# A decoder layer's attention prologue in another order: shared keys first, group 1 behind the first maxima, the token sort moved ahead

### Which function is being tuned?

```python
q = x @ Wqa @ Wqb                     # 16 heads of 32 plain + 64 rotated values
ckv = x @ Wkva                        # 128 compressed values + 64 rotated, shared by all heads
kv = compressed_kv @ Wkvb             # keys (32) and values (32) of each head
qf = concat(q_nope, rope(q_pe)); kf = concat(k_nope, rope(k_pe))
probs = softmax(mask(qf @ kf.T / sqrt(96)))
x = x + (probs @ v) @ Wo
# expert by token id, 4 experts:
expert_ids = minimum(clip(token_ids, 0, 24999) // 6250, 3)
y = (silu(h @ W[e].T) * (h @ W[e].T)) @ W[e].T   # W is ctx_2048 in all three places
x = x + y
# gated experts: the two best of 8 by sigmoid(logits), and a shared expert
x = x + shared + routed
```

### Which lines change?

It reorders the start of the attention block. The first batch's tokens come in three loads (tile 0, tile 1, tiles 2 and 3), and the statistics wait for each; the inverse root is taken in two halves. The row of ones is written by GpSimd instead of VectorE. The shared rotated keys are projected before the queries and sent first; group 0 is projected as E, O, ckv, K, N, then the values, and group 1 comes behind the maxima and shifts of group 0. The sort's matmuls write into the sums bank in the prologue, and VectorE does the sort there. The weights `wo` are split ahead of group 1's rotation. In step 0 the maxima of group 1 start three fills later and end behind `values(0, 2)`, and the shifts behind `values(0, 3)`. The steps after it keep their order.

```diff
-        self.order += [("qa", 0), ("E", 0), ("O", 0), ("N", 0), ("ckv", 0), ("K", 0), ("kpe", 0)]
-        self.order += [(kind, 1) for kind in "EONK"] + [("NEG", 0)] + [("V", 0, t) for t in range(TB)]
+        self.order += [("kpe", 0), ("qa", 0), ("E", 0), ("O", 0), ("ckv", 0), ("K", 0), ("N", 0)]
+        self.order += [("V", 0, t) for t in range(TB)] + [("NEG", 0)] + [(kind, 1) for kind in "EONK"]
...
-        if n == 0:
-            names.append(("sort",))
...
+            def shared_keys(k):
+                sp.wait_ge(s_kpe, k // NG + 1)
+                first = (k % 2) * GROUP
+                sp.dma_start(KT[0:ROPE, first:first + GROUP, :],
+                             kps.unsqueeze(1).to_broadcast([ROPE, GROUP, SEQ])).then_inc(s_kp[k % 2], 16)
+
             def operands(k):
 
+                if k < 2:
+                    shared_keys(k)
                 sp.wait_ge(s_rope, 2 * k + 2)
                 spread(QT[0:HALF, :, :], rot[:, 0, :], k)
                 spread(QT[HALF:ROPE, :, :], rot[:, 1, :], k)
-                sp.wait_ge(s_ts, pj.count["K", k])
+                sp.wait_ge(s_ts, max(pj.count["K", k], pj.count["N", k]))
                 spread(QT[ROPE:QK, :, :], nst[:, :], k)
                 spread(KT[ROPE:QK, :, :], kst[:, :], k)
-                if k % NG < 2:
-                    sp.wait_ge(s_kpe, k // NG + 1)
-                    first = (k % 2) * GROUP
-                    sp.dma_start(KT[0:ROPE, first:first + GROUP, :],
-                                 kps.unsqueeze(1).to_broadcast([ROPE, GROUP, SEQ])).then_inc(s_kp[k % 2], 16)
+                if k >= 2 and k % NG < 2:
+                    shared_keys(k)
...
-            inverse_root(0, mv1, var1, rstd1, s_mv1, s_p1, s_rs1)
+            for i in range(2):
+                part = slice(2 * i, 2 * i + 2)
+                pool.wait_ge(s_mv1, 2 * i + 2)
+                g.tensor_tensor(out=var1[:, part], in0=mv1[:, part, 1], in1=epsc[:, part], op=ALU.add).then_inc(s_p1, 1)
+                pool.wait_ge(s_p1, i + 1)
+                g.tensor_tensor(out=rstd1[:, part], in0=var1[:, part], in1=half[:, part], op=ALU.pow).then_inc(s_rs1, 1)
+            pool.wait_ge(s_rs1, 2)
+            g.memset(KT[QROW:QROW + 1, :, :], 1.0).then_inc(s_row, 1)
+            pool.wait_ge(s_row, 1)
             g.memset(pad[:, :], 0.0).then_inc(s_pad, 1)
             pool.wait_ge(s_pad, 1)
             g.iota(pad[:, DIM:DIM + 1].bitcast(I32), [[0, 1]], base=TOKENS, channel_multiplier=1).then_inc(s_pad, 1)
+            kpe_sum(0)
             rope_sums(0)
-            kpe_sum(0)
-            rope_sums(1)
             pool.wait_ge(s_pad, 2)
             clear_first(pool, keep, pad)
+            split_wo()
+            rope_sums(1)
             inverse_root(1, mv1, var1, rstd1, s_mv1, s_p1, s_rs1)
-            split_wo()
...
             def place_tokens(do):
-                ps = tile("sort")
-                sort.on_vector(v, do, ps, keep.pos_b[:, :], keep.ex_b[:, :])
-                dve.sem_inc(s_tv, 1)
+                dve.wait_ge(s_counted, 1)
+                sort.on_vector(v, do, SUM, keep.pos_b[:, :], keep.ex_b[:, :])
                 dve.sem_inc(s_sorted, 1)
...
             def ln1_stats(b):
-                dve.wait_ge(s_x[b], 16)
+                if b > 0:
+                    dve.wait_ge(s_x[b], 16)
                 for t in range(TB):
+                    if b == 0 and t < 3:
+                        dve.wait_ge(s_x0[t], 16)
                     v.bn_stats(st1[:, t, :], rows(b, t)).then_inc(s_c1, 1)
                 for t in range(TB):
                     dve.wait_ge(s_c1, b * TB + t + 1)
                     v.bn_aggr(mv1[:, t, :], st1[:, t, :]).then_inc(s_mv1, 1)
 
             def ln1_norm(b):
-                dve.wait_ge(s_rs1, b + 1)
+                dve.wait_ge(s_rs1, b + 2 if b > 0 else 1)
                 if b > 0:
                     dve.wait_ge(s_pj, pj.index["xT", b - 1, DC - 1] + 1)
                 for t in range(TB):
+                    if b == 0 and t == 2:
+                        dve.wait_ge(s_rs1, 2)
                     v.tensor_scalar(out=xn1[:, t, :], in0=rows(b, t), scalar1=mv1[:, t, 0:1], scalar2=rstd1[:, t:t + 1],
                                     op0=ALU.subtract, op1=ALU.mult).then_inc(s_xn, 1)
...
-            v.memset(KT[QROW:QROW + 1, :, :], 1.0).then_inc(s_row, 1)
+            do = Chain(dve, s_chain)
             ln1_stats(0)
             ln1_norm(0)
             copy_odd("xT", 0, xT)
+            pick_tokens(do)
             dve.wait_ge(s_wp, 16 * 6)
+            rope_kpe(0)
             rope_E(0)
             rope_O(0)
-            rope_kpe(0)
+            place_tokens(do)
+            copy_odd("V", 0, V)
+            dve.wait_ge(s_cst, 9)
+            for f in range(NF):
+                neg_max(0, f)
             rope_E(1)
             rope_O(1)
             ln1_stats(1)
-            dve.wait_ge(s_cst, 9)
-            for f in range(NF):
-                neg_max(0, f)
-            copy_odd("V", 0, V)
-            do = Chain(dve, s_chain)
             for n in range(GROUPS):
                 b, gi = divmod(n, NG)
                 k, m, w = n + 2, n + 1, n - 1
                 fresh_values = gi == 0 and n > 0
                 if k < GROUPS:
                     rope_E(k)
+                if n == 0:
+                    rope_O(k)
...
-                    if f == 1 and k < GROUPS:
+                    if f == 1 and 0 < n < GROUPS - 2:
...
-                if n == 0:
-                    pick_tokens(do)
-                    ln1_norm(1)
-                    place_tokens(do)
-                if gi == 0 and n > 0 and b + 1 < BATCH:
+                if gi == 0 and b + 1 < BATCH:
...
@@ -634,14 +649,14 @@
             copy_tile(xT[:, 0, :], "xT", 0, 0)
             copy_tile(xT[:, 2, :], "xT", 0, 2)
             copy_tile(qaT[:, :], "qa", 0)
-            queries(0)
             copy_tile(cT[:, :], "ckv", 0)
             keys(0)
+            queries(0)
+            copy_tile(V[:, 0, :], "V", 0, 0)
+            copy_tile(V[:, 2, :], "V", 0, 2)
+            maxima(0)
             queries(1)
             keys(1)
-            maxima(0)
-            copy_tile(V[:, 0, :], "V", 0, 0)
-            copy_tile(V[:, 2, :], "V", 0, 2)
...
             pe.wait_ge(s_cst, 8)
             xT_tiles(0)
             pe.wait_ge(s_wa, 16 * 2)
+            kpe(0)
             qa(0)
+            pe.wait_ge(s_pick, 1)
+            sort.on_tensor(te, SUM).then_inc(s_counted, 1)
             pe.wait_ge(s_wp, 16 * 6)
-            for kind in "EON":
-                query(kind, 0)
+            query("E", 0)
+            query("O", 0)
             ckv(0)
             key(0)
-            kpe(0)
-            for kind in "EON":
-                query(kind, 1)
-            key(1)
+            query("N", 0)
+            for t in range(TB):
+                values_tile(0, t)
             pe.wait_ge(s_row, 1)
             for f in range(NF):
                 maxima(0, f)
             shifts(0)
-            for t in range(TB):
-                values_tile(0, t)
+            for kind in "EON":
+                query(kind, 1)
+            key(1)
...
+                late = 3 if n == 0 else 0
...
-                if follow:
-                    maxima(m, 0)
+                if follow and 0 >= late:
+                    maxima(m, 0 - late)
...
-                    maxima(m, 1)
+                if follow and 1 >= late:
+                    maxima(m, 1 - late)
                 if project:
...
-                if follow:
+                if follow and 6 >= late:
+                    maxima(m, 6 - late)
+                scores(n, 8)
+                if follow and 7 >= late:
+                    maxima(m, 7 - late)
+                scores(n, 9)
+                if follow and 8 >= late:
+                    maxima(m, 8 - late)
+                scores(n, 10)
+                if n == 0:
                     maxima(m, 6)
-                scores(n, 8)
-                if follow:
-                    maxima(m, 7)
-                scores(n, 9)
-                if follow:
-                    maxima(m, 8)
-                scores(n, 10)
+                    pe.wait_ge(s_sorted, 1)
                 values(n, 0)
                 if follow:
-                    maxima(m, 9)
+                    maxima(m, 9 - 2 * (n == 0))
                 first_sums(n)
                 if follow:
...
-                if follow:
+                if n == 0:
+                    maxima(m, 9)
+                elif follow:
                     shifts(m)
...
                 if n == 0:
-                    ps = tile("sort")
-                    pe.wait_ge(s_pick, 1)
-                    sort.on_tensor(te, ps).then_inc(s_pj, 1)
+                    maxima(m, 10)
...
+                if n == 0:
+                    shifts(m)
...
-            sp.dma_start(keep.x1[:, 0:TB, :], ext["x"].rearrange("(t p) d -> p t d", p=P)[:, 0:TB, :]).then_inc(keep.s_x0, 16)
```

(3 more changed lines are left out.)

### Where does the old version spend its time?

One profiled execution on the slowest core, in us unless ns is written; L12 is line 12 of the kernel. 1 busy time (PEld: TensorE's weight loads), 2 busy tenths in 40 slices (PEclk: granted clock), 3 DMA queues, 4 the chain that ended last, 5 costly groups with the idle time before them and its releaser, 6 DMA issues. The chain is left out here.

```text
span 1102.2 us, 14495 instructions
## 1 busy us (share of the span) xinstructions
PE 961.8 (87%) x3938; PEld 515.1 (47%) x3939; DVE 476.7 (43%) x1250; ACT 314.2 (29%) x596; POOL 377.0 (34%) x353
## 2 busy tenths in 40 slices
PE   4798998899898998999279998399888999999993
PEld 2344454455445553454168887134333444444441
DVE  4556565766767664674722332463552000000000
ACT  1033232323333332333323332133111232332321
POOL 2543344455644363448400000430352223233231
PEclk9798999999999998999679999599998999999997
DMA  7732444334522254553023332352574454554542
GB/s 295 168 85 65 81 87 62 68 71 90 129 59 62 54 128 88 116 144 110 35 95 133 120 129 90 92 166 96 185 268 169 103 95 88 100 87 95 91 80 38
DMA packets 50813, 118.93 MB, mean 108 GB/s; under 512 B 6160, under 2 KB 6160, under 8 KB 48976
## 3 DMA queue, kind: packets, MB, share of 16 engines
q1 hardware_dynamic: 28336, 63.97, 24.8%
q0 software_dynamic: 11216, 29.76, 12.2%
q10 hardware_dynamic: 11216, 24.65, 6.1%
HBM read 47.18 MB, written 50.07 MB: 88 GB/s over the span
## 5 line engine op out<-in xcount | busy, mean ns | idle before, releaser
L784 PE MATMUL scoresT<-QT,KT 97*128 97x128 f32 (+3 forms) x512 | 170.5, 441 | 16.8 <-DMA QT<-negs 14.3
L603 ACT ACTIVATE PT<-scoresT 128x512 f32<-128x512 f32 (+1 forms) x176 | 98.1, 559 | 181.5 <-PE scoresT L786 171.4
L1198 PE MATMUL c_H<-w,c_xT 128*128 x312 | 143.6, 603 | 0.9 <-issue 0.2
L457 DVE CUSTOM_DVE_ANT_0 maxima<-maxima,masked 128x128 f32<-128x128 f32 (+3 forms) x256 | 121.4, 506 | 51.1 <-PE maxima L761 49.4
L1253 DVE TENSOR_TENSOR c_a<-c_H,c_sil 128x256 f32<-128x256 f32 x51 | 21.6, 424 | 224.4 <-ACT c_sil L1234 224.4
L784 PEld LDWEIGHTS scoresT<-QT,KT 97*128 97x128 f32 x512 | 86.2, 192 | 57.1 <-issue 30.4
L1198 PE MATMUL c_Y<-w,c_aT 128*128 (+1 forms) x204 | 96.2, 594 | 1.8 <-ACT c_aT L1240 0.9
L761 PE MATMUL maxima<-KT,QT 96*128 96x128 f32 (+3 forms) x256 | 90.2, 406 | 1.6 <-DVE negmax L457 1.3
L1198 PEld LDWEIGHTS c_H<-w,c_xT 128*128 128x128 f32 x312 | 56.1, 189 | 62.5 <-issue 61.5
L270 POOL TENSOR_TENSOR rot<-rot 128x512 f32<-128x512 f32 x16 | 20.3, 1270 | 167.6 <-DVE rot L438 167.6
L1624 POOL DMA_INDIRECT out<-c_y,tokens_cur x39 | 61.3, 1572 | 39.0 <-POOL tokens_cur L1620 32.6
(11 more groups left out here) (229 smaller groups left out, 1601.2 us busy)
## 6 DMA issues: line engine op xcount, KB each, us to landing
xn<-xs_c SPq DMA_DIRECT2D x39, 288.0 KB, 3.4
xs_c<-pad ACTq DMA_DIRECT2D x36, 288.0 KB, 2.5
QT<-rot SPq DMA_DIRECT2D x32, 256.0 KB, 5.0
w<-in_w SPq DMA_DIRECT2D x8, 1024.0 KB, 5.6
xn<-xs_b SPq DMA_DIRECT2D x19, 256.0 KB, 2.6
ys_b<-xn ACTq DMA_DIRECT2D x19, 256.0 KB, 2.1
xs_b<-pad ACTq DMA_DIRECT2D x18, 256.0 KB, 2.6
w<-in_w SPq DMA_DIRECT2D x9, 512.0 KB, 3.5
```

Of the source, the lines that this page charges most:

```text
L457: last = v.tensor_tensor_reduce(out=part, in0=part, in1=masked[:, SEQ - w:], scale=1.0, scalar=LOWEST, op0=ALU.add, op1=ALU.max, accum_out ...
L603: a.activation(PT[j][:, heads[0]:heads[-1] + 1, :], ST[i % 2][:, 0:len(heads) * w].rearrange("p (h q) -> p h q", q=w), ACT.Exp).then_inc(s ...
L784: te.matmul(ps[:, x * w:(x + 1) * w], KT[0:QROW + 1, slot, j * P:(j + 1) * P], QT[0:QROW + 1, slot, j * P:], start=(x == 0), stop=False)
L1198: last = self.nc.tensor.matmul(out, l, r, start=(c == 0 and n == 0), stop=(c == chunks - 1 and n == len(terms) - 1))
```

### How long did it take before?

| quantity | value |
|---|---|
| median of 3 runs | 1109.02 us (1104.52 to 1109.18) |
| profiled execution, its own time | 1103.95 us |
| span of that execution | 1102.2 us |
| PE busy (TensorE matmul) | 961.8 us, 87% |
| DVE busy (VectorE) | 476.7 us, 43% |
| POOL busy (GpSimd) | 377.0 us, 34% |
| ACT busy (ScalarE) | 314.2 us, 29% |
| PE busy from 0 to 10, 10 to 20, 20 to 30, 30 to 40 us | 0.00, 5.26, 8.56, 6.98 us |
| PE busy from 40 to 50, 50 to 60, 60 to 70, 70 to 80 us | 7.71, 8.87, 9.94, 9.81 us |
| PE busy from 80 to 90, 90 to 100 us | 4.35, 10.00 us |
| granted clock of PE from 40 to 50, 50 to 60 us | 0.60, 0.54 of full speed |

### What was predicted before the run?

The first 92 us were taken as bound by a hand-over chain and VectorE's sort, not engine throughput. 3.5 + 4.4 - 2.4 gave about 5.5 us, with 1 more likely from the shorter start: 1102.5 us, range 1097 to 1106.5.

### What happened to the run time?

The edit cost 0.95% of the run time.

The changed kernel is slower: 1118.07 us median of 6 runs (1115.18 to 1121.02), against 1107.93 us for the kernel before in the same 6 rounds. The ratio is 1.0095, with a 95% interval from 1.0071 to 1.012. The profiled execution of the changed kernel took 1118.11 us, with a span of 1116.4 us.

What follows compares the result with a forecast made beforehand.

Steps and rivals of the forecast that it cites:

- The norm 2.6 us earlier, since the memset leaves VectorE's queue: Start of the kernel: without that memset and with smaller first loads, statistics start near 5 us, norm near 9; 2.6 won.
- Queries 1 us later, keys 1 us earlier, for the rotated keys that all heads share come first: First projections: eight shared-key matmuls of 3.6 us go ahead of the queries; queries about 1 us later, keys 1 earlier.
- First maxima near 40 us: Before step 0: with group 1 moved behind the maxima, the first keys' spread lands near 40 and maxima start there; 3.5 won.
- Scores near 57 us, the value tiles hidden and group 1's projections in their place: Before step 0: value tiles' 5.66 us hidden, group 1's eight matmuls replace them at similar price; scores near 57, not 60.5.
- 4.4 us from the sort that leaves step 0: End of step 0: waits of 1.55 and 3.59 us go, about 1 us remains; 4.4 us won with the two matmuls.
- Group 1's spreads 2.4 us late: Step 0: group 1's spreads land near 65, some 2.4 us after the delayed maxima want them; a loss.
- The strongest way to slower: Step 0: group 1's rotation lands 8 us later than reckoned, stalls the step, about 1112 us; slower overall given 0.05.

### Why was the prediction wrong?

The change was forecast to save about 6.5 us (1102.5) and cost about 10 (1118.07, ratio 1.0095). In the terms of its sum: the first row maxima were put 3.5 us earlier and came 2.8 us later, for GpSimd's work beside VectorE's was priced at nothing (with that work held back they came 2.5 us earlier); and the operands of group 1 were put 2.4 us late, and TensorE waited 5.26 us for them and then worked at half the clock. (Group 0 and group 1 are the first two groups of four heads; step 0 works on the scores of group 0 and the maxima of group 1.) Two causes of similar size carry the outcome, and each was shown by taking it away:

- **Operands of group 1 that land late in step 0.** The spreads are the DMA transfers that lay a group's queries and keys over the partitions. With group 1 projected ahead of the first maxima again, and step 0 in its old order, the kernel took 1112.61 us, 5.5 us less.
- **GpSimd's work on top of VectorE's at the start, and beside the first spreads.** With the memset, the clears and the split of the output weights held back, it took 1111.53 us, 6.5 us less.

With both taken away, and group 1 rotated ahead of the clears, it took 1105.40 us. That is 12.7 us less than the changed kernel, where the two parts add up to 12.0, and a ratio of 0.9988 (0.9962 to 1.0014) to the kernel before.

The traces put like sizes on the two. Against the kernel before, the negated maxima of group 2 (ScalarE) came 8.1 us later in the changed kernel (120.46 against 112.39), 3.2 later with group 1 ahead (115.55), 2.5 later with GpSimd's work held back (114.84), and 3.2 earlier with both taken away and group 1 rotated early (109.23): 4.9, 5.6 and 11.2 us less. Of these last 3.2 us, 1.8 were left at group 15 (499.58 against 501.38), and the median was 2 us below that of the kernel before (1105.40 against 1107.35), which the interval does not tell from no gain. So even without the two costs, the forecast 6.5 us are not there.

Step by step:

- *The norm 2.6 us earlier, since the memset leaves VectorE's queue.* The start was right: the norm began at 9.45 us instead of 11.56. The end was wrong. The memset went to GpSimd, where it ran from 10.61 to 14.12, and the third of the four norm instructions lasted from 10.59 to 14.40; the transposes began at 15.35 instead of 13.86. With the memset held back the norm took 2.14 us and the transposes began at 11.76. The Trainium skill, "SBUF — State Buffer", section "Who interferes with whom", states that a VectorE tensor_scalar in its two-port mode and a GpSimd instruction shut each other out, for they share a pair of ports. The times agree: that norm instruction took 3.81 us and ended 0.28 us behind the memset; in which mode it ran the trace doesn't show.
- *Queries 1 us later, keys 1 us earlier, for the rotated keys that all heads share come first.* The queries came 4.55 us later (27.57 against 23.02), 1.1 of them from the projections' later start (19.70 against 18.58) and 3.4 from the shared keys' eight matmuls, which the prediction had reckoned at 3.6 and hoped to win back with the norm; and the spread of the first keys was issued 4.15 us later (37.72 against 33.57).
- *First maxima near 40 us.* They began at 46.36. The last spread landed 8.0 us after its issue, with the clears on the way at the same time; with the clears held back it took 6.3. The other gate was VectorE: the sort's 57-wide compare, 0.22 us before, took 5.32 us beside the split, and TensorE waited 6.06 us for the bank that VectorE should have emptied. With clears and split held back the maxima began at 43.69, with the memset held back as well at 41.08. This step failed: the sort was moved to where VectorE was idle, but GpSimd was not, and the sum priced it at nothing. The split and the clears were held back together; the times point at the split for the compare, which ended at 43.21, just behind the third of the split's four subtracts (43.13). The same section states that a VectorE instruction with two inputs in SBUF contends with a GpSimd instruction that reads SBUF, and calls the shared ports an exclusive lock. Here the wait was longer than any one instruction: none of the split's instructions took over 1.26 us, and the compare waited through several that followed each other without a gap.
- *Scores near 57 us, the value tiles hidden and group 1's projections in their place.* Group 1's projections did cost about what the value tiles had: from the first shifts to the first scores it took 6.8 us (57.36 to 64.13), before 6.3 (54.22 to 60.52). The value tiles were not hidden, for their last two matmuls waited as said. The scores were 3.6 us late, 2.8 of them from the maxima.
- *4.4 us from the sort that leaves step 0.* The waits did go: the transposes of batch 1 waited 0.30 and 0.24 us instead of 0.52 and 3.59, and the 1.55 us ahead of the counting matmuls left step 0 with them.
- *Group 1's spreads 2.4 us late.* This step failed too. TensorE waited 5.26 us, and the sum missed two things. The one landing that the prediction read, 6.0 us, is that of a spread of the first keys that followed the first two of its group by 4 us. Four spreads in a row took longer to land: here 10.1 us from the first issue to the last landing (65.72, and 8.2 us behind 67.61), and as long in the kernel before, where group 2's were issued from 76.60 on and the last landed 8.3 us behind 78.49. Nor was the clock counted: behind the idle 5.1 us TensorE was granted 0.50 from 75.8 to 86.5 us, 1.2 GHz instead of 2.4, and the pairs of scores over 384 columns took 1.48 us instead of the 0.81 they take at full clock. Step 0 lasted 36.2 us; with group 1 ahead of the first maxima, 28.5; in the kernel before, with the sort in it, 30.7.

The strongest way to slower had been named: group 1's rotation and spreads 8 us later than reckoned. They landed at 75.8 instead of 65, and the price named, about 1112, was too low. The split of the weights did not delay that rotation, as had been feared (it ended at 44.35, and the rotation waited until 63.19 for VectorE): the late start did, and the longer landing.

How much late operands cost is seen best in two kernels that differ only in GpSimd's order. With group 1's rotation behind the held-back split TensorE waited 5.81 us in step 0 and the kernel took 1114.47 us (ratio 1.0063); with the rotation ahead of the clears the wait was gone and it took 1105.40 (0.9988), although its scores had started 2.2 us later.

Left open: the memset alone gave 1111.15 us, and the clears and the split alone 1112.56, more together than both at once, and the runs of each spread over 7 to 10 us. How the 6.5 us divide between them isn't settled by the times. In the traces the negated maxima of group 2 came 1.4 us earlier than in the changed kernel with the memset held back alone (119.11), 5.1 with the clears and the split (115.37) and 5.6 with all of it (114.84), so most is the clears' and the split's. But the trace with the memset held back alone is that of the slowest of its ten runs, and the median of the ten is 6.9 us below the changed kernel's, which that 1.4 doesn't explain.

### What carries over to other kernels?

Before work is moved onto an engine that is idle, or into a stretch where it is, look at what VectorE and GpSimd do in the same microseconds: a memset that left VectorE's queue for GpSimd's still stretched the norm from 2.1 to 5.75 us. Work that is put off must be followed to the place where its result is wanted, through every transfer on the way; take the landing time from a group issued in the same way, not from a spread whose neighbours went out well ahead of it. A wait of TensorE costs more than its length when the clock falls behind it: here 5.1 us idle were followed by 10.7 us at a granted clock of 0.50.

### What did the runs show that was not expected?

A tiny VectorE instruction can wait for a run of GpSimd instructions: 57 values per partition took 5.32 us beside the split, and 0.22 without it. A 3.51 us memset of a single partition on GpSimd stretched one norm instruction over 128 partitions to 3.81 us, where four take 2.14 without it. In the kernel before, the same split ran beside VectorE's maxima, which read one input from PSUM and one from SBUF, and those did not slow down: the last, 512 wide, took 0.70 us there (at 53.31) and 0.70 in the changed kernel (at 56.46), where GpSimd was idle. The Trainium skill, in the section named above, states that a VectorE instruction with at most one input from SBUF, outside its two-port modes, does not contend; that agrees.
